# Top-p attention over a graph: one exponential instruction per tile, and other moves around the threshold search

## The diff under test

The exponential of a tile is one instruction over 4096 columns whose accumulator is the row's mass. The rest of the diff: VectorE counts the first tile's entries below the guess (`count_first`) in place of ScalarE's Sign pass, between the takes of tile 1 and tile 2; the moments are made before tile 0's logits, and `invert_spread` comes after two of its takes; the mask is issued before the maximum of tile t + 3, and the last tile's mask in two halves; all duplicates of the second step's queries are made by VectorE; GpSimd's guesses are arranged anew.

```diff
@@ -277,6 +278,9 @@
+        def masks_before(step, t):
+            return (NT + 1) * step + t
+
         STORES = 3
@@ -457,8 +461,6 @@
                     pe.wait_ge(k_copied, n - 1)
-                if n >= NB + 2 and n - 2 < NB + BEFORE_LAST:
-                    pe.wait_ge(q_twice, n - NB - 1)
                 if n >= NB:
@@ -491,8 +493,10 @@
                 buf = t % BUFS
-                pe.wait_ge(masked, NT * step + t + 1)
+                pe.wait_ge(masked, masks_before(step, t) + 1)
                 for f in range(NB):
+                    if t == NT - 1 and f == NB // 2:
+                        pe.wait_ge(masked, masks_before(step, t) + 2)
                     if f >= 2:
@@ -555,9 +559,8 @@
                 pe.wait_ge(k_copied, NB * (step + 1))
-                logits_of(step, 0, range(0, 2))
                 moments_of(step)
-                logits_of(step, 0, range(2, NC))
+                logits_of(step, 0)
                 logits_of(step, 1)
@@ -657,7 +660,6 @@
                         keys, part = keys_of(g)
-                        act.activation(q_sb[DA:2 * DA, cols], ps_logits[0:DA, i, 0:BANK], ACT.Copy).then_inc(q_twice, 1)
                         act.activation(keys, ps_logits[DA:2 * DA, i, 0:BANK], ACT.Copy, accum_out=part).then_inc(k_copied, 1)
@@ -687,10 +689,8 @@
                 act.wait_ge(max_ready, n + 1)
-                for half in range(2):
-                    cols = slice(half * (N // 2), (half + 1) * (N // 2))
-                    act.activation(bufs[:, buf, cols], bufs[:, buf, cols], ACT.Exp, bias=neg_max[:, buf:buf + 1],
-                                   accum_out=half_mass[:, buf, half:half + 1]).then_inc(exp_ready, 1)
+                act.activation(bufs[:, buf, :], bufs[:, buf, :], ACT.Exp, bias=neg_max[:, buf:buf + 1],
+                               accum_out=mass_of[:, buf:buf + 1]).then_inc(exp_ready, 1)
@@ -699,12 +699,14 @@
                 act.wait_ge(point_ready, n + 1)
-                act.wait_ge(exp_ready, 2 * n + 2)
+                act.wait_ge(exp_ready, n + 1)
                 act.wait_ge(eval_ready, before)
                 act.activation(unused[:], bufs[:, buf, :], ACT.Relu, scale=-1.0, bias=point[:, buf, 0:1],
-                               accum_out=raw[:, buf, 0:1]).then_inc(eval_ready, 1)
+                               accum_out=raw[:, buf, 0:1]).then_inc(eval_ready, 2 if t == 0 else 1)
                 act.wait_ge(density_ready, n + 1)
                 act.activation(point[:, buf, 1:3], expo[:, buf, 1:3], ACT.Exp).then_inc(nodes_ready, 1)
+                if t == 0:
+                    return
                 act.wait_ge(eval_ready, before + 1)
@@ -911,15 +913,12 @@
                 restart()
-                pool.wait_ge(exp_ready, 2 * (n + 1))
-                link(pool.tensor_tensor(mass, half_mass[:, par, 0:1], half_mass[:, par, 1:2], add))
+                pool.wait_ge(exp_ready, n + 1)
                 link(pool.tensor_tensor(x, mass, root[:], ALU.pow))
...
                 pool.sem_inc(guess_ready, 1)
-                beside(pool.tensor_scalar(tenth, mass, 1.0 - TOP_P, None, mul))
-                beside(pool.tensor_scalar(off_total[:, par, :], dropped[:], mass, None, mul))
                 beside(pool.tensor_scalar(minus_x, x, -1.0, None, mul))
@@ -935,15 +934,20 @@
                 before = passes(step, t)
+                mass = mass_of[:, par:par + 1]
                 restart()
+                beside(pool.tensor_scalar(off_total[:, par, :], dropped[:], mass, None, mul))
+                link(pool.tensor_scalar(tenth, mass, 1.0 - TOP_P, None, mul))
                 pool.wait_ge(nodes_ready, n + 1)
...
                 link(pool.tensor_scalar(found, relu, tenth, inv_cut, add, mul))
-                beside(pool.tensor_scalar(few, found, N - FEW, 2.0, ALU.is_gt, mul))
+                beside(pool.tensor_scalar(few, found, N - FEW, 2.0 if step == 0 else 16.0, ALU.is_gt, mul))
                 link(pool.tensor_scalar(found, found, (AHEAD if step == 0 else 0.0) - N / 2.0, 8.0 * N, add, low))
...
                 pool.wait_ge(eval_ready, before + 2)
+                if t == 0:
+                    pool.wait_ge(counted, step + 1)
                 link(pool.tensor_scalar(gap, sign, -0.5, found, mul, add))
@@ -954,7 +958,7 @@
                 link(pool.tensor_scalar(grown, grown, 0.05, 20.0, high, low))
-                link(pool.tensor_tensor(second, grown, cut, mul))
+                link(pool.tensor_scalar(second, grown, cut, few, mul, high))
                 pool.sem_inc(guess_ready, 1)
@@ -964,7 +968,10 @@
                 link(pool.tensor_scalar(spacing, spacing, 1.0, twice, add, mul))
+                beside(pool.tensor_tensor(half_back, half_back, spacing, mul))
+                beside(pool.tensor_scalar(gap_back, gap_back, AHEAD, spacing, add, mul))
                 link(pool.tensor_scalar(tilt, tilt, 0.5, None, add))
+                link(pool.tensor_tensor(tilt, tilt, second, mul))
@@ -975,16 +982,14 @@
                 link(pool.tensor_scalar(crossed, raw[:, par, 2:3], -1.0, raw[:, par, 1:2], mul, add))
-                beside(pool.tensor_scalar(gap, crossed, half_back, gap_back, mul, add))
+                beside(pool.tensor_scalar(move, crossed, half_back, gap_back, mul, add))
                 link(pool.tensor_scalar(count, crossed, -1.0, crossed, mul, high))
                 link(pool.tensor_scalar(count, count, SHRINK, None, add))
-                beside(pool.tensor_scalar(move, gap, AHEAD, spacing, add, mul))
                 link(pool.tensor_tensor(count, count, minus_one[:], ALU.pow))
...
                 link(pool.tensor_scalar(move, move, -0.8, None, high))
-                link(pool.tensor_scalar(grown, move, tilt, 1.0, mul, add))
-                link(pool.tensor_scalar(grown, grown, move, 1.0, mul, add))
-                link(pool.tensor_scalar(top_of[:, par:par + 1], grown, second, few, mul, high))
+                link(pool.tensor_scalar(grown, move, tilt, second, mul, add))
+                link(pool.tensor_scalar(top_of[:, par:par + 1], grown, move, second, mul, add))
                 pool.sem_inc(guess_ready, 1)
@@ -1078,6 +1083,7 @@
                                           accum_out=part).then_inc(k_copied, 1)
+                    if step == 1:
                         dve.wait_ge(q_copied, n + 1)
@@ -1112,6 +1118,13 @@
                 dve.reciprocal(model[:, 2, :], model[:, 5, :]).then_inc(inv_sd_ready, 1)
+
+            def count_first(step):
+
+                restart()
+                dve.wait_ge(point_ready, NT * step + 1)
+                link(dve.tensor_scalar(below[:], bufs[:, 0, :], point[:, 0, 0:1], None, ALU.is_lt, ALU.add, accum_out=s[:, 4:5]))
+                dve.tensor_scalar(raw[:, 0, 1:2], s[:, 4:5], 2.0, -float(N), ALU.mult, ALU.add).then_inc(counted, 1)
@@ -1321,13 +1334,22 @@
                 restart()
+                if t < NT - 1:
+                    dve.scalar_tensor_tensor(out=e, in0=e, scalar=next_below, in1=e, op0=is_gt, op1=mul,
+                                             accum_out=kept[:, t:t + 1]).then_inc(masked, 1)
+                else:
+                    for half in range(2):
+                        part = e[:, bass.ts(half, N // 2)]
+                        dve.scalar_tensor_tensor(out=part, in0=part, scalar=next_below, in1=part, op0=is_gt, op1=mul,
+                                                 accum_out=kept_half[:, half:half + 1]).then_inc(masked, 1)
+                    dve.wait_ge(masked, masks_before(step, t) + 2)
+                    link(dve.tensor_tensor(kept[:, t:t + 1], kept_half[:, 0:1], kept_half[:, 1:2], add))
                 if ahead:
                     maximum(step, t + 3)
-                dve.scalar_tensor_tensor(out=e, in0=e, scalar=next_below, in1=e, op0=is_gt, op1=mul,
-                                         accum_out=kept[:, t:t + 1]).then_inc(masked, 1)
                 if t % 2:
                     pair = slice(t - 1, t + 1)
-                    dve.wait_ge(masked, NT * step + t + 1)
+                    if t < NT - 1:
+                        dve.wait_ge(masked, masks_before(step, t) + 1)
                     link(dve.tensor_scalar(kept[:, pair], kept[:, pair], 1e-12, None, ALU.max))
@@ -1339,15 +1361,15 @@
                 build_qk(step)
-                take(step, 0, 0)
-                take(step, 0, 1)
                 spread_moments(step)
                 for t in range(4):
-                    for c in range(2 if t == 0 else 0, NC):
+                    for c in range(NC):
                         take(step, t, c)
+                        if t == 0 and c == 1:
+                            invert_spread(step)
                     maximum(step, t)
-                    if t == 0:
-                        invert_spread(step)
+                    if t == 1:
+                        count_first(step)
                 for t in range(NT):
```

(3 more changed lines are left out.)

## The computation

```python
h = maximum(layernorm(x), 0)              # x: (4096, 128)
Xf = Xa = h;  R = rownormalised(adj + I)  # adj: (4096, 4096)
for n in range(2):
    q = Xa @ W1.T @ W2.T;  k = Xa @ W3.T
    probs = softmax(q @ k.T)              # (4096, 4096)
    # keep the largest entries of a row until their sum reaches 0.9
    A = probs * keep;  A = A / A.sum(-1)
    Xf = R @ Xf;  Xa = A @ Xa
    Z = Z + Xf @ U1[n].T + Xa @ U2[n].T
out = x + layernorm(h + Z) * ln_g + ln_b
```

## Where the time went without the edit

| | before |
|---|---|
| median of 3 runs | 1910.47 us (1908.80 to 1911.93) |
| profiled execution: time, span | 1915.29 us, 1913.5 us |
| busy share of the span | PE 84%, DVE 88%, ACT 72%, POOL 63% |
| mean granted TensorE clock | 0.93 |
| mask of a tile (L1326, 128x4096) | 4483 ns, 64 times |
| search's first pass (L1163, 128x4096) | 4484 ns, 65 times |
| DVE busy in 0 to 85 us / 85 to 930 us | 55.51 us / 762.46 us |
| DVE busy in 930 to 1020 us / 1020 to 1870 us | 64.92 us / 764.48 us |
| POOL busy in 930 to 1020 us | 69.71 us |

### Profiler output for the unedited kernel

How to read it: one execution, slowest core, us unless ns; L and a number is a source line. 1 busy time by engine, 2 the same in 40 slices (tenths; PEclk the granted TensorE clock), 3 DMA queues, 4 the chain that set the end, 5 groups by cost and what they waited for, 6 DMA issues and landing times.

```text
span 1913.5 us, 26016 instructions
## 1 busy us (share of the span) xinstructions
PE 1600.6 (84%) x8012; PEld 1192.7 (62%) x8012; DVE 1685.7 (88%) x3991; ACT 1384.5 (72%) x1571; POOL 1200.5 (63%) x2426
## 2 busy tenths in 40 slices
PE   5779999899999899997849759596995998799883
PEld 3456777677767677776436547474764766576672
DVE  6789999899999999984679999998988998989888
ACT  4668888788888788886488648484875878687851
POOL 0536666366666366661478748676886788788860
PEclk9889999899999999999869979797998999899996
DMA  6245555355555455545222222022321332221222
GB/s 234 91 174 177 184 171 172 125 184 171 176 174 177 157 173 180 182 142 204 66 79 82 80 66 94 29 94 89 94 65 36 95 94 89 82 93 65 77 83 71
DMA packets 67672, 233.08 MB, mean 122 GB/s; under 512 B 6848, under 2 KB 28672, under 8 KB 62464
## 3 DMA queue, kind: packets, MB, share of 16 engines
q1 hardware_dynamic: 62112, 163.47, 26.4%
q10 hardware_dynamic: 5344, 67.32, 9.4%
HBM read 218.45 MB, written 12.32 MB: 121 GB/s over the span
## 4 chain that ended last, share of the span: by engine, by line
POOL 29%; DVE 27%; PE 25%; issue 11%; ACT 6%; DMA 1%; ACTq 1%; DVEq 0%; POOLq 0%; SPq 0%
PE ps_adj L529 8%; PE ps_turn L502 6%; DVE small L1169 5%; POOL g L941 5%; PE ps_logits L478 4%; DVE bufs L1125 4%; PE ps_att L516 4%; DVE below L1163 4%; DVE bufs L1326 3%; ACT probs_t L726 2%; POOL g L984 2%; DVE window L1184 1%; DVE small L1183 1%; POOL g L982 1%; POOL g L983 1%
## 5 line engine op out<-in xcount | busy, mean ns | idle before, releaser
L502 PE MATMUL ps_turn<-eye_sb,bufs 128*128 128x128 f32 x2048 | 328.1, 308 | 246.3 <-DVE bufs L1326 195.6
L726 ACT ACTIVATE probs_t<-ps_turn 128x512 f32<-128x512 f32 x512 | 287.2, 597 | 312.0 <-PE ps_turn L502 300.3
L502 PEld LDWEIGHTS ps_turn<-eye_sb,bufs 128*128 128x128 f32 x2048 | 245.3, 154 | 332.1 <-DVE bufs L1326 205.9
L516 PE MATMUL ps_att<-probs_t,xa 128*128 128x256 f32 x1920 | 429.9, 382 | 1.4 <-ACT probs_t L726 1.4
L516 PEld LDWEIGHTS ps_att<-probs_t,xa 128*128 128x128 f32 x1920 | 360.0, 190 | 90.9 <-issue 42.4
L1163 DVE SCALAR_TENSOR_TENSOR below<-bufs,top_of 128x4096 f32<-128x4096 f32 x65 | 291.5, 4484 | 67.4 <-POOLq L988 56.6
L1169 DVE MAX8 small<-below 128x8 f32<-128x256 f32 x1040 | 345.7, 410 | 0.0
L1125 DVE TENSOR_SCALAR_CACHE_REDUCE bufs<-ps_logits 128x1024 f32<-128x1024 f32 x256 | 301.3, 1210 | 14.0 <-PE ps_logits L478 12.7
L1326 DVE SCALAR_TENSOR_TENSOR bufs<-bufs,tests 128x4096 f32<-128x4096 f32 x64 | 286.9, 4483 | 19.1 <-remote 13.8
L478 PE MATMUL ps_logits<-k_sb,q_sb 64*128 64x512 f32 x1024 | 264.4, 632 | 4.6 <-DVE bufs L1125 4.4
L692 ACT ACTIVATE bufs<-bufs,neg_max 128x2048 f32<-128x2048 f32 x128 | 254.6, 1993 | 4.5 <-DVE neg_max L1131 4.5
(11 more groups left out here) (255 smaller groups left out, 2055.1 us busy)
## 6 DMA issues: line engine op xcount, KB each, us to landing
adj_buf<-adj_t SPq DMA_DIRECT2D x256, 512.0 KB, 4.5
xf<-adj ACTq DMA_DIRECT2D x32, 2048.0 KB, 7.6
z_sum<-z_pair SPq DMA_DIRECT2D x30, 128.0 KB, 1.8
xa<-x SPq DMA_DIRECT2D x8, 256.0 KB, 5.2
probs_t<-x SPq DMA_DIRECT2D x1, 2048.0 KB, 11.0
x_shifted<-probs_t SPq DMA_DIRECT2D x1, 2048.0 KB, 6.9
xa_next<-fin SPq DMA_DIRECT2D x16, 128.0 KB, 2.0
xf_next<-fin SPq DMA_DIRECT2D x16, 128.0 KB, 2.0
```

The source lines that it names most:

```text
L502: mm = pe.transpose(ps_turn[:, f % 2, j * P:(j + 1) * P], bufs[:, buf, blk * P:(blk + 1) * P], eye_sb[:])
L516: mm = pe.matmul(ps_att[:, 0:2 * P], xa[:, j, :], probs_t[:, j, :], start=(j == 0), stop=(j == NT - 1))
L726: act.activation(probs_t[:, 4 * f:4 * f + 4, par * P:(par + 1) * P], ps_turn[:, f % 2, :].rearrange("p (j i) -> p j i", i=P), ACT.Copy).th ...
```

## A guess before measuring

It took VectorE's searches, started by GpSimd's thresholds, to set the pace. Middle of step 1 -7, start of step 1 -6, start of step 0 +1, end of step 0 -3, end of step 1 +0.4: about -15, so 1895 us (1880 to 1907).

## Timing with the edit

Run time stayed within half a per cent, down by 0.48%.

The changed kernel takes 1901.17 us (median of 5 runs, 1900.14 to 1902.34); the kernel before took 1910.47 us beside it (5 runs too). The ratio is 0.9952, 95% interval 0.9941 to 0.9963: 9.3 us faster.

What follows compares the result with a forecast made beforehand.

Steps and rivals of the forecast that it cites:

- VectorE's searches wait for GpSimd's thresholds: Whole kernel: VectorE, busy 88% of the span, sets the pace, and each tile's search starts when GpSimd hands it a threshold.
- the middle of a step: Waits for step 1's last guess, 56.6 us in all: 7 us to be won over step 1, nothing over step 0.
- a last guess about 1 us shorter: GpSimd's work per tile: without the sum of the halves, the last guess is about 1 us shorter by estimate.
- 0.28 us a tile less on ScalarE: ScalarE's exponential: one pass of 3709 ns for two halves of 1993 ns, a gain of about 0.28 us a tile.
- GpSimd's period stays the same: GpSimd gets about as many instructions back in the middle guess, so where it is the bound the period stays.
- Start of step 0: First search about 1 us later: eight takes of tiles 2 and 3, 9.7 us, stand behind VectorE's count and fill a wait.
- Start of step 1: First search about 6 us sooner: the reciprocal no longer waits for logits, and the Sign pass runs on VectorE beside the Relu.
- End of step 0: 3 us sooner together: the halved mask lets TensorE start 2.2 us sooner, and ScalarE has five copies fewer.
- End of step 1: VectorE itself is last there, and the extra add costs 0.4 us.
- The total: Whole kernel: the sum of the terms, about 15 us less, giving 1895 us.

## Looking back

### Why the prediction was right in its direction and wrong in its terms

The main cause of the 9.3 us is the addition of the two half sums, which GpSimd no longer makes. With one exponential as the only change the kernel took 1903.8 us (0.9952 of the kernel before, as the whole change); with one exponential and the addition kept it took 1910.1 us (1.0001); with all of the change but the one exponential 1910.9 us (1.0003). The addition was dropped only together with the two halves of the exponential, so what it would bring beside two halves isn't shown.

- That VectorE's searches wait for GpSimd's thresholds held: the waits for the last guess fell from 56.6 to 33.7 us. But the prediction took all of the 56.6 us for the middle of a step, and 14.8 of them are the one wait ahead of step 1's first search. For step 1 it forecast 7 us. By the traces its searches took 8.0 us less, or 4.1 us less than in the kernel before with one exponential and the addition kept, which takes as long as the kernel before and whose trace lies nearer to its median.
- The reason given for that term failed, so its size came out near in part by luck. The prediction built it on a last guess about 1 us shorter and on 0.28 us a tile less on ScalarE, and held that GpSimd's period stays the same because instructions come back in the middle guess. The 0.28 us on ScalarE bought nothing. The instructions did come back: GpSimd's list for a tile of step 1 has 46 small instructions before and after, 45 with one exponential alone, and 45 with the rearranged guesses taken back, which left the time as it was (1902.1 against 1901.2 us). Yet the gain stayed. Behind its first search, step 1's waits for the last guess were 38.5 to 41.7 us in the three kernels that make the addition and 30.9 to 37.0 us in the five that don't.
- How 0.27 us of addition (from its start to that of the next instruction) comes to 6.3 us (9 by the two ratios, each to the kernel before beside it) is shown in part. Between the two kernels that differ by it alone, the traces differ by 4.3 us in step 1's searches, 1.5 us in the passage between the steps and 0.9 us ahead of the first search; 13 of step 1's 32 intervals between searches are equal. GpSimd's list is a serial chain, 25.6 us from one tile to the next in the kernel with the addition kept (1397.65 to 1423.26), and VectorE's mask of 4.48 us stops it on the way: the next search waited 3.08 us where seven instructions of the last guess were left behind the mask, 2.79 us with six and 0.95 us with three. By these traces, dropping an instruction pays where it changes what is left behind the mask. Why the one instruction that came back elsewhere cost nothing stays open.
- Start of step 0, forecast 1 us later: the missized term. The first search started 1.75 us later and the second 4.65 us later, and with the count left to ScalarE in step 0 the kernel took 1894.7 us, 6.4 us less. The prediction saw that the takes of tiles 2 and 3 would stand behind VectorE's count of tile 0. It missed that the first search, freed of them, would have been ready 4.6 us sooner than before (79.72 against 84.30), which the other moves at the start had bought, and that 3 us more would go to the first mask (below).
- Start of step 1, forecast 6 us sooner. The passage between the steps as a whole became 7.8 us shorter (9 forecast with the end of step 0), which leaves 4.0 us for the start of step 1. The reciprocal ran 2.6 us sooner, but the point of tile 0 only 0.5 us (943.35 to 942.87): on ScalarE it stands behind the exponential of tile 1, which began 0.3 us later than before (939.17). The second count started 3.5 us sooner (955.82 to 952.30); what is more than 0.5 us of that comes behind the point, where the Sign pass has left ScalarE.

The exponential of tile 1 and the point of tile 0 on ScalarE at the start of step 1, in the timeline of after; the accumulator of the first ends where the second begins:

```profile
939.17 3.71 ACT L692 ACTIVATE bufs<-bufs,neg_max 128x4096 f32<-128x4096 f32 x1 [1.38 <-DVE neg_max L1144]
942.78 0.19 ACT L692 ACTIVATION_READ_ACCUMULATOR bufs<-bufs,neg_max 128x1 f32 x1
942.87 0.19 ACT L700 ACTIVATE point<-expo 128x1 f32<-128x1 f32 x1
```

- End of step 0, forecast 3 us sooner: 3.8 us by the traces. The last search started 3.6 us later than before, and the build of the next keys after it 0.1 us sooner (910.65 to 910.52).
- End of step 1, forecast 0.4 us longer: 1.95 us shorter by the traces, of which 1.75 us is a shorter wait ahead of the last mask (3.64 to 1.89 us), not a part of the work. The cost of the halved mask and its extra add came out as forecast: from the mask's start to the next instruction 4.86 us, 4.53 before.
- The total, 15 us forecast and 9.3 us measured, was too large mainly by the cost of step 0's start: 6.4 us where 1 was forecast.

### What to carry to other kernels

When an engine's small instructions form the serial loop that the others wait for, look for what can leave its list: one 128x1 addition of 0.27 us was worth 0.5% here, and 0.28 us saved on an engine that waits for that loop was worth nothing. The number of instructions alone doesn't tell the time: the list had 46 for a tile before and after. Look, too, at where that engine is stalled: in the traces here the others waited for what was left of its list behind the stall. A pass moved to an idle engine costs what it holds back behind it in that engine's order: a 4.5 us count ahead of eight takes cost 6.4 us. If a change bundles several moves, time each alone, because gains and losses of the same size can cancel.

### What the hardware showed that was not expected

The first mask of the kernel starts late, behind the branches that skip the fallback: by 3.9 us before and 6.8 us after. VectorE's timeline of before, from the last test to that mask (the profile names "remote" as what ended the wait):

```profile
99.27 0.14 DVE L1154 TENSOR_REDUCE bad_any<-bad_any 1x1 f32<-1x4 f32 x1
103.27 4.49 DVE L1326 SCALAR_TENSOR_TENSOR bufs<-bufs,tests 128x4096 f32<-128x4096 f32 x1 [3.85 <-remote]
```

After:

```profile
100.95 0.14 DVE L1167 TENSOR_REDUCE bad_any<-bad_any 1x1 f32<-1x4 f32 x1
107.91 4.48 DVE L1338 SCALAR_TENSOR_TENSOR bufs<-bufs,tests 128x4096 f32<-128x4096 f32 x1 [6.81 <-remote]
```

The DMA queues in that wait, before (99.4 to 103.3 us; queue, kind: packets, MB, share of 16 engines):

```profile
q10 hardware_dynamic: 60, 0.72, 43.3%
q14 instruction: 1, 0.01, 0.5%
```

And after (101.1 to 107.9 us):

```profile
q10 hardware_dynamic: 136, 2.06, 81.8%
q1 hardware_dynamic: 89, 0.30, 12.3%
q14 instruction: 1, 0.01, 0.3%
```

In both one packet of instructions is fetched, which suggests that the mask waits for its code; no run shows that by itself. The wait was 3.9 us where the other queues fell silent early, and 6.8 us where they kept the DMA engines 94% busy; it was 6.1 us with them 69% busy in the changed kernel with the count of step 0 left to ScalarE. In all four variants of the changed kernel it was 6.1 to 6.9 us, and 3.6 and 4.0 us in the two of the kernel before. Whether the queued transfers lengthen the fetch, or where the changed code lies among the fetched blocks, stays open: no run changed one of them alone. The shorter wait ahead of the last mask of step 1 (1.8 to 3.2 us in the changed kernel and its variants, 3.6 to 4.0 in the others) goes the other way; in the changed kernel and three of its variants another wait of 3.3 to 3.5 us stands two masks earlier, where the kernel before has 1.0 us, so that part of it was moved and not saved. The fetch itself goes with what the Trainium skill says (Runtime: NRT & Kernel Launch, Instruction fetch mechanics): a taken branch whose target isn't in the window of loaded pages forces a DMA fetch of that page before execution goes on. The trace agrees as far as one packet of the instruction queue lies in each wait.

GpSimd's 128x1 instructions, else 0.2 to 0.6 us, took 4.41 and 4.43 us where VectorE ran its mask and its first pass (4.48 and 4.49 us). From the timelines of both engines in the kernel before with one exponential and the addition kept:

```profile
1404.83 4.48 DVE L1325 SCALAR_TENSOR_TENSOR bufs<-bufs,tests 128x4096 f32<-128x4096 f32 x1
1404.97 4.41 POOL L979 TENSOR_SCALAR g<-g 128x1 f32<-128x1 f32 x1
...
1412.40 4.49 DVE L1162 SCALAR_TENSOR_TENSOR below<-bufs,top_of 128x4096 f32<-128x4096 f32 x1 [3.08 <-POOLq L987]
1412.66 4.43 POOL L940 TENSOR_SCALAR g<-raw,g,point 128x1 f32<-128x1 f32 x1 [0.35 <-POOL top_of L986]
```

The Trainium skill (SBUF — State Buffer, SBUF: two separate sides) has a pair of ports that VectorE and GpSimd lock against each other for a whole instruction, among others where VectorE's instruction has two SBUF inputs and GpSimd's reads SBUF. The trace agrees: both passes of VectorE have two such inputs, and each of the two GpSimd instructions ends within 0.3 us of the pass that it met. Such stalls are part of why GpSimd's list takes a whole tile's time.
